# Two transformer layers on eight cores: phases over the whole sequence, replaced by an order of work by query tile

**Trace summary.** One profiled execution on the slowest core, in us unless ns is written; L12 is line 12 of the kernel. 1 busy time (PEld: TensorE's weight loads), 2 busy tenths in 40 slices (PEclk: granted clock), 3 DMA queues, 4 the chain that ended last, 5 costly groups with the idle time before them and its releaser, 6 DMA issues.

```text
span 3203.5 us, 35467 instructions; the slowest of 8 cores (3185.6 to 3203.5 us)
## 1 busy us (share of the span) xinstructions
PE 2531.5 (79%) x12456; PEld 890.8 (28%) x12456; DVE 772.2 (24%) x1042; ACT 1545.5 (48%) x1816; POOL 64.9 (2%) x122
## 2 busy tenths in 40 slices
PE   5567888788873899998848878887888774989989
PEld 1111222122221344343213322222222221434334
DVE  4542222222223021120252322223222230112110
ACT  2248999898910302302212259994999501230310
POOL 0000000000000000000000000000000000000000
PEclk9657999899996999999969989998999986999999
DMA  4000000000016624314011110001000037452531
GB/s 119 0 1 7 1 1 1 1 1 1 1 17 106 120 37 83 70 36 79 1 20 20 24 24 1 1 1 27 1 1 1 7 50 136 81 90 57 110 72 50
DMA packets 27046, 116.65 MB, mean 36 GB/s; under 512 B 2816, under 2 KB 2816, under 8 KB 17664
## 3 DMA queue, kind: packets, MB, share of 16 engines
q0 software_dynamic: 20832, 97.53, 17.7%
q1 hardware_dynamic: 3168, 8.46, 0.7%
q10 hardware_dynamic: 2880, 8.39, 0.7%
HBM read 203.50 MB, written 8.39 MB: 66 GB/s over the span
## 4 chain that ended last, share of the span: by engine, by line
PE 56%; ACT 20%; DVE 9%; issue 7%; DMA 6%; another core or an unknown queue 3%; ACTq 0%; DVEq 0%; POOLq 0%; POOL 0%
ACT POOL L450 18%; PE PS_A L552 6%; PE PS_A L400 5%; PE PS_B L552 5%; DMA POOL<-w_h 5%; PE PS_A L564 3%; PE PS_E L564 3%; PE PS_D L564 3%; PE PS_B L564 3%; PE PS_C L415 3%; PE PS_D L415 3%; PE PS_A L808 2%; PE PS_B L486 2%; PE PS_C L419 2%
## 5 line engine op out<-in xcount | busy, mean ns | idle before, releaser
L450 ACT ACTIVATE POOL<-PS_A,ebias 128x1024 bf16<-128x1024 f32 x512 | 570.5, 1114 | 111.6 <-PE PS_C L421 45.9
L450 ACT ACTIVATE POOL<-PS_B,ebias 128x1024 bf16<-128x1024 f32 x512 | 568.1, 1110 | 10.8 <-PE PS_C L421 5.3
L552 PE MATMUL PS_A<-BIG,POOL 128*128 128x512 bf16 x1024 | 253.9, 393 | 158.0 <-DMA POOL<-w_h 139.5
L598 ACT ACTIVATE BIG<-PS_A,bcols 128x512 bf16<-128x512 f32 x128 | 88.0, 687 | 532.5 <-PE PS_A L552 532.4
L400 PE MATMUL PS_A<-BIG,POOL 64*128 64x512 bf16 x512 | 193.6, 378 | 171.7 <-ACT POOL L450 166.6
L552 PE MATMUL PS_B<-BIG,POOL 128*128 128x512 bf16 x1024 | 248.2, 386 | 0.0
L400 PE MATMUL PS_B<-BIG,POOL 64*128 64x512 bf16 x512 | 193.3, 378 | 46.2 <-ACT POOL L450 17.6
L459 DVE RECIPROCAL PF<-PS_C 128x512 f32<-128x512 f32 x32 | 107.5, 3358 | 496.1 <-PE PS_C L421 496.1
L459 DVE RECIPROCAL PF<-PS_E 128x512 f32<-128x512 f32 x32 | 107.5, 3358 | 454.8 <-PE PS_E L421 454.8
L415 PE MATMUL PS_D<-POOL 128*64 128x512 bf16 x512 | 205.9, 402 | 5.9 <-ACT POOL L450 5.6
L417 PE MATMUL PS_C<-POOL 128*64 128x512 bf16 x512 | 209.7, 410 | 0.0
(11 more groups left out here) (159 smaller groups left out, 3262.7 us busy)
## 6 DMA issues: line engine op xcount, KB each, us to landing
POOL<-w_h POOLq DMA_DIRECT2D x64, 1024.0 KB, 8.5
POOL<-w_h POOLq DMA_DIRECT2D x2, 8192.0 KB, 57.7
X<-xT SPq DMA_DIRECT2D x4, 1024.0 KB, 16.4
X<-xT ACTq DMA_DIRECT2D x4, 1024.0 KB, 12.4
POOL<-wqkv_kv POOLq DMA_DIRECT2D x16, 256.0 KB, 4.5
POOL<-wqkv_q POOLq DMA_DIRECT2D x16, 256.0 KB, 3.9
yT<-X SPq DMA_DIRECT2D x16, 256.0 KB, 2.0
yT<-X ACTq DMA_DIRECT2D x16, 256.0 KB, 2.0
```

The costliest lines, as they stand in the source:

```text
L450: act.activation(pool(psb_off + (s % 2) * 1024, 1024), AB[s % 2][:, :], AF.Exp, bias=ebias[:, c:c + 1], scale=0.125).then_inc(A.e, 1)
L552: t = pe.matmul(up_bank(uc), pool(w + dc * 512 + j * 128, 128), h_of(ts, dc), start=(dc == 0), stop=(dc == NCH - 1))
L598: act.activation(BIG1[:, uc * 512:uc * 512 + 512], up_bank(uc), AF.Gelu, bias=b_col(48, uc)).then_inc(F.ge, 1)
```

**Timings so far.**

| | before |
|---|---|
| time, median of three runs | 3216.04 us |
| the profiled execution: its time / span of its slowest core | 3204.51 us / 3203.5 us |
| TensorE matmuls busy | 2531.5 us (79%), 12456 matmuls |
| ScalarE busy | 1545.5 us (48%) |
| of that the exponentials (L450, 512 and 512) | 570.5 and 568.1 us, 1114 and 1110 ns each |
| idle ahead of these exponentials | 111.6 and 10.8 us |
| VectorE busy | 772.2 us (24%) |
| reciprocals among it (L459, 32 and 32) | 107.5 and 107.5 us, 3358 ns each |
| granted TensorE clock, slowest core | 0.913 of full speed |
| HBM read | 203.50 MB |

**Task.**

```python
x = x + attn_a(layernorm(x), wq, wk, wv, fcq_w, fcq_b, ..., fco_w, fco_b)
x = x + ffn(layernorm(x), w1, b1, w2, b2)
x = x + attn_b(layernorm(x), w_qkv, w_proj, b_proj)
x = x + ffn(layernorm(x), w1, b1, w2, b2)
# x: (8, 2048, 1024) float32; 16 heads of 64 in both attentions, softmax over all 2048 keys
# attn_a: q = z @ wq @ fcq_w + fcq_b (through a width of 64; k and v alike), fco, bias
# attn_b: q, k, v from one w_qkv (1024 x 3072), w_proj, b_proj
# ffn: gelu(x @ w1 + b1) @ w2 + b2, hidden width 4096, the same weights in both layers
```

**Modification.** The engines' programs are now made from one list of units of work. A query tile u is 512 tokens; tiles 0 to 3 are the first layer's, 4 to 7 the second's. The attention of a tile is 64 slots of two steps each, and after the matmuls of each slot every engine carries out the units that the list puts there: of the tile before (projection, layernorm, feed-forward) and of the tile before that (the second layer's K, V and Q, stored to HBM). Each engine goes through the list in order.

PSUM: two score buffers of two banks, one output and one row-sum bank, and two banks (F0, F1) that all the other units share in turn. Half of X is kept in SBUF at a time, the rest goes to HBM and back. K of both layers, and V and Q of the second, are read back from HBM per head pair. w1, w2 and w_qkv are cast once from HBM to HBM at the start, and bf16 blocks of 512 KB then come through a ring of six slots, the feed-forward's anew for each tile. The sums for the layernorm take bf16 input in place of f32, V is computed in the layout that attention needs, with no transposes, and fcv and fco are multiplied together once for the first layer. The row sums' outputs are copied out of PSUM before the reciprocal.

```diff
+def fill_first():                       # slots of tile 0
+    s = [[] for _ in range(64)]
+    for c in range(1, 8):
+        spread(s, 8 * c - 8, 8 * c, ka_units(c))
+    spread(s, 1, 60, (("fvo", c, h) for c in range(8) for h in range(2)))
...
+def fill_a(v):                          # slots of tiles 1 to 3
+    u = v - 1
+    s = [[] for _ in range(64)]
+    next_q(s, v)
+    if u:
+        spread(s, 0, 4, kb_units(u - 1))
+    spread(s, 4, 8, (("proj", u, e) for e in range(8)))
+    for e in range(8):
+        s[4 + e // 2 + 1].append(("prep", 2, u, e))
+    s[10].append(("stat", 2, u))
+    spread(s, 12, 16, (("apply", 2, u, c) for c in range(8)))
+    if u:
+        spread(s, 9, 15, (("vb", u - 1, i) for i in range(8)))
+        q = list(qb_units(u - 1))
+        spread(s, 15, 18, q[:7])
+    s[18].extend(("up", u, i) for i in range(32))
+    if u:
+        s[18].extend(q[7:])
+    spread(s, 22, 58, down_units(u, 0, 32))
+    s[59].append(("stat", 3, u))
+    spread(s, 60, 64, (("apply", 3, u, c) for c in range(8)))
+    return s
...
+def fill_b(v):                          # slots of tiles 4 to 7; none for tile 4
+    u = v - 1
+    s = [[] for _ in range(64)]
+    if u < 4:
+        return s
+    carry = list(down_units(u - 1, 22, 32)) if u > 4 else []
+    spread(s, 0, 2, carry[:2])
+    spread(s, 2, 10, (("proj", u, e) for e in range(8)))
...
+    s[20].extend(("up", u, i) for i in range(32))
+    spread(s, 21, 64, down_units(u, 0, 22))
+    return s
...
+def order_of_work():
+    yield from prologue()
+    for u in range(8):
+        slots = fill_first() if u == 0 else fill_a(u) if u < 4 else fill_b(u)
+        for g in range(64):
+            yield "att", u, g // 8, g % 8
+            yield from slots[g]
+        if u == 3:
+            yield from between()        # tile 3 to its end, K/V/Q of tiles 2 and 3
+    yield from tail()                   # tile 7
...
+        def pe_program(pe):
+            for un in work:
+                kind = un[0]
+                if kind == "att":
+                    s = 2 * (64 * un[1] + 8 * un[2] + un[3])
...
+                    if s + 2 not in (512, 1024):
+                        pe_scores(pe, s + 2)
+                        pe_scores(pe, s + 3)
+                    pe_values(pe, s)
+                    pe_values(pe, s + 1)
...
+        def act_program(act):
+            for un in work:
+                kind = un[0]
+                if kind == "att":
+                    u, c, d = un[1:]
+                    for s in (2 * (64 * u + 8 * c + d), 2 * (64 * u + 8 * c + d) + 1):
...
+                        if s >= 4:
+                            act.wait_ge(s_pv, s - 3)
+                        act.wait_ge(s_s, s + 1)
...
+                elif kind in ("kb", "qb"):
+                    t0, c = un[1:]
...
+                    act.wait_ge(*freed(un))
...
+                elif kind == "up":
+                    u, uc = un[1:]
+                    act.wait_ge(*full(un))
...
+                    act.activation(chunk(HID, uc), bank(un)[:, :], AF.Gelu,
+                                   bias=b_col(48, uc)).then_inc(s_free[bank_of[un]], 1)
...
+            for n, name in enumerate(blocks):            # SyncE: the ring of weights
...
+                if n >= NSLOT:
+                    sp.wait_ge(*full(last_user[n - NSLOT]))
+                sp.dma_start(block(name), src).then_inc(s_w[n % NSLOT], 16)
```

More of the change, by code:

```diff
@@ L14 @@
 D = 1024
-NCH = 8
+QW = 512
+NT = 4
+KC = 16
 NPAIR = 8
[L17 to L21, removed]
-EPS = 1e-5
[L24 to L58, removed]
+EPS = 1e-5
+NSLOT = 6
+def prologue():
+    for c in range(8):
+        yield "prep", 1, 0, c
+    yield "stat", 1, 0
+    for t in range(NT):
+        if t + 1 < NT:
+            for c in range(8):
+                yield "prep", 1, t + 1, c
+        for c in range(8):
+            yield "apply", 1, t, c
+        if t + 1 < NT:
+            yield "stat", 1, t + 1
+        yield "zqk", t
+        yield "zv", t
+    yield from ka_units(0)
@@ new lines, in ka_units, with kb_units, qb_units, down_units @@
+def ka_units(c):
+    for t in range(NT):
+        yield "ka", c, t
+        if t:
+            yield "kan", c, t - 1
+    yield "kan", c, NT - 1
+    yield "qa", 0, c
+    yield "qan", 0, c
+def kb_units(t):
+    for c in range(8):
+        yield "kb", t, c
+        if c:
+            yield "kbn", t, c - 1
+    yield "kbn", t, 7
+def qb_units(t, lo=0):
+    for c in range(lo, 8):
+        yield "qb", t, c
+        if c:
+            yield "qbn", t, c - 1
+    yield "qbn", t, 7
+def down_units(u, lo, hi):
+    for i in range(lo, hi):
+        yield "down", u, i // 4, i % 4
+        if u < NT and i % 4 == 3:
+            yield "prep", 3, u, i // 4
@@ new lines, in spread, with next_q @@
+def spread(slots, lo, hi, units):
+    units = list(units)
+    n = len(units)
+    for i, un in enumerate(units):
+        slots[lo + i * (hi - lo) // n].append(un)
+def next_q(slots, u):
+    if u < 3:
+        for c in range(7):
+            slots[8 * c + 10].append(("qa", u + 1, c))
+            slots[8 * c + 12].append(("qan", u + 1, c))
+    if u and u <= 3:
+        slots[2].insert(0, ("qa", u, 7))
+        slots[3].insert(0, ("qan", u, 7))
+def fill_first():
[3 more added lines that the diff above has]
+    spread(s, 1, 60, (("fvo", c, h) for c in range(8) for h in range(2)))
+    s[61].append(("abias",))
+    next_q(s, 0)
+    return s
@@ new lines, in between @@
+def between():
+    yield from kb_units(2)
+    for e in range(8):
+        yield "proj", 3, e
+        yield "prep", 2, 3, e
+    yield "vb", 2, 0
+    yield "vb", 2, 1
+    yield "stat", 2, 3
+    for i in range(2, 8):
+        yield "vb", 2, i
+    for c in range(8):
+        yield "apply", 2, 3, c
+    for i in range(32):
+        yield "up", 3, i
+    yield from down_units(3, 0, 32)
+    yield "qb", 2, 0
+    yield "stat", 3, 3
+    yield from qb_units(2, 1)
+    for c in range(8):
+        yield "apply", 3, 3, c
+    yield from kb_units(3)
+    for i in range(8):
+        yield "vb", 3, i
+    yield from qb_units(3)
+    yield "bstart",
@@ new lines, in fill_b @@
+def fill_b(v):
[6 more added lines that the diff above has]
+    spread(s, 2, 10, (("proj", u, e) for e in range(8)))
+    for e in range(8):
+        s[2 + e + 1].append(("prep", 2, u, e))
+    s[11].append(("stat", 2, u))
+    spread(s, 13, 17, (("apply", 2, u, c) for c in range(8)))
+    spread(s, 10, 19, carry[2:])
+    s[20].extend(("up", u, i) for i in range(32))
+    spread(s, 21, 64, down_units(u, 0, 22))
+    return s
@@ new lines, in tail @@
+def tail():
+    u = 7
+    yield from down_units(6, 22, 26)
+    for e in range(8):
+        yield "proj", u, e
+        yield "prep", 2, u, e
+    yield from down_units(6, 26, 28)
+    yield "stat", 2, u
+    yield from down_units(6, 28, 32)
+    for c in range(8):
+        yield "apply", 2, u, c
+    for i in range(32):
+        yield "up", u, i
+    yield from down_units(u, 0, 32)
+def order_of_work():
[8 more added lines that the diff above has]
+    yield from tail()
@@ L79, in build @@
+    vb_h = nc.dram_tensor("vb_h", [8, 128, T], BF16, kind="Internal").ap()
+    qb_h = nc.dram_tensor("qb_h", [4, 8, 128, QW], BF16, kind="Internal").ap()
+    xs_h = nc.dram_tensor("xs_h", [4, 128, 4096], F32, kind="Internal").ap()
+    work = list(order_of_work())
     with ExitStack() as ctx:
@@ new lines, in build @@
+        HF = sbt("HID", [128, 8192], F32)
+        WR = sbt("WR", [128, NSLOT * 2048], BF16)
+        PRJ = sbt("PRJ", [128, 8192], BF16)
+        XN = sbt("XN", [128, 4096], BF16)
+        XN3 = sbt("XN3", [128, 4096], BF16)
+        XSQ = sbt("XSQ", [128, 4096], BF16)
+        OT = sbt("OT", [128, 2 * 4096], BF16)
+        PB = sbt("PB", [128, 4 * 1024], BF16)
+        QT = sbt("QT", [128, 4096], BF16)
+        ST = sbt("ST", [128, 4096], BF16)
+        KB = sbt("KB", [128, 3 * 2048], BF16)
+        VR = sbt("VR", [128, 2 * 2048], BF16)
@@ new lines, in build @@
+        ABIAS = sbt("ABIAS", [128, 8], F32)
+        KM = sbt("KM", [128, 32], F32)
+        KX = sbt("KX", [128, 8], F32)
+        KMB = sbt("KMB", [128, 32], F32)
+        KXB = sbt("KXB", [128, 8], F32)
+        QXA = sbt("QXA", [128, 32], F32)
+        QX = sbt("QX", [128, 32], F32)
+        EB = sbt("EB", [128, 16], F32)
+        EBB = sbt("EBB", [128, 32], F32)
+        S0 = pst("S0", [128, 1024], F32)
+        S1 = pst("S1", [128, 1024], F32)
+        SB = (S0, S1)
+        PO = pst("PO", [128, 512], F32)
@@ L138, in build @@
[L138 to L166, removed]
@@ L185, in build @@
[L185 to L207, removed]
@@ L209, in pe_layernorm @@
[L209 to L218, removed]
@@ L263, in norm_psum @@
-        def norm_psum(i):
-            return PS_D[0:1, 0:512] if i % 2 == 0 else PS_E[0:1, 0:512]
-        def norm_sq(sq_off, i):
-            return pool(sq_off if i % 2 == 0 else MB + 8192)
-        def pe_knorm(pe, A, c, sq_off):
-            for sl in range(4):
```

(257 more changed lines are left out.)

1263 lines of the change are left out of this document (558 added, 705 removed).

**Estimate beforehand.** TensorE should bound nearly everything: 1310 us of matmuls outside attention plus 920 us of steps make 2230 us; tiles 0 and 4 (84), the start (90) and stalls with layernorm chains (about 160) bring 2560 us, 8 in 10 between 2380 and 2790.

**Outcome.** New time over old: 0.9367, so faster.

The changed kernel takes 0.9367 of the time of the kernel before (95% interval 0.9232 to 0.9501): 6.3% faster, 2988.4 and 3022.84 us in its undisturbed runs. In two more of its runs four cores had a lower clock throughout; they are left out of the ratio. The forecast was 2560 us, range 2380 to 2790.

What follows compares the result with a forecast made beforehand.

Steps and rivals of the forecast that it cites:

- The direction: Whole kernel: faster by over 2% at chance 0.94, within 2% at 0.03, slower at 0.03.
- TensorE's need: Whole kernel: matmuls outside attention take 1310 us and attention's 1024 steps 920 us, sum 2230 us.
- some 5900 matmuls outside attention: Outside attention, as transposes and f32 sums go: some 5900 matmuls stay, at 0.222 us each, 1310 us.
- 0.9 us for each step: Attention: a step falls from 1.01 us to 0.9 us as two are taken together; 920 us for 1024.
- The 139.5 us of waits for weights: TensorE's 139.5 us of weight waits should shrink, since loads run ahead through six slots.
- the term for stalls: Added to TensorE's 2230 us: tiles 0 and 4, 84 us; start, 90 us; ordered waits with layernorm chains, about 160 us.
- The start: Loading and first layernorm, before the tiles: 90 us added.
- Tiles 0 and 4: Tiles with little work beside attention, still bound by the exponentials: 256 x 0.33 = 84 us added.
- The ordered waits: Exponentials queue behind units in ScalarE's list and TensorE waits for them; with the layernorm chains about 160 us.
- The mechanism of ScalarE's list: Exponentials wait until an earlier-listed unit's matmuls end, then TensorE waits: some 2.2 us in 10 to 16 slots per tile.
- The slower side that was named: Ordered waits and two PSUM banks stop overlap in most slots: about 3230 us; slower was given 0.03.

**Why the prediction was wrong in size and right in direction.**

**The main cause.** The kernel became 6.3% faster, and not 20%, mostly because the gain of the work's new order was eaten by in-order waits. ScalarE goes through one list; a unit's activation that waits for its matmuls holds back exponentials whose scores are ready, and TensorE then waits for these. With the exponentials put one slot ahead in ScalarE's list, and nothing else changed, the kernel took 2737 us in place of about 3005 (ratios 0.852 and 0.9367 to the kernel before). The 6.3% that remained may well come from elsewhere: taking the attention's steps in pairs with four buffers, done alone in the kernel before, gave 3.9% (3203 to 3080 us). In the changed kernel a tile of bare attention takes 136 us where it took 150; what the pairs are worth there in tiles with units was not tested.

**The direction and TensorE's need were right.** The prediction held TensorE to need 2230 us: some 5900 matmuls outside attention at 0.222 us, and 0.9 us for each step. On core 1, whose trace has every matmul, TensorE is busy 2340.0 us in the changed kernel, and 2227.2 us with ScalarE's list reordered. That this comes so close is in part luck: 6064 matmuls stay outside attention, and a step takes about 0.8 us. (This is an estimate: two steps and a unit of eight matmuls take 3.36 us where nothing waits, and the eight at 0.22 us make 1.76 of them.) The 139.5 us of waits for weights, which were to shrink, did vanish; no run has isolated what that alone was worth.

**The step that failed is the term for stalls.** The prediction gave 90 us to the start, 84 to tiles 0 and 4, and 160 to ordered waits and layernorm chains, 334 us in all; TensorE stands still 648.5 us. The start took less (64.8 us). Tiles 0 and 4 took 198.3 us, nearly all in tile 0. The ordered waits were the largest miss: in the six tiles with units beside the attention TensorE stands still 312.4 us, and 73.1 us more between the layers and at the end. The mechanism of ScalarE's list was named, with 2.2 us in 10 to 16 slots of each tile, but its size was wrong. With that list reordered the 312.4 us fall to 162.6.

The sum also held no price for a lower clock. In tile 2 the first 18 slots, with most of K, V and Q, took 172 us at a mean granted clock of 0.81, and 108 us at 0.94 with ScalarE's list reordered (a mix of the two levels, 1.2 and 2.4 GHz). Where the granted clock is 0.50, the weight loads of such a unit start 0.43 us apart (at 834.12, 834.54 and 834.97 us), in place of 0.22 us at 1.00. Reordering the list took 144 us of idle time and 113 us of busy time away. The squares for the layernorms hold ScalarE back as well: it waited 222.4 us in all for the sums that they read, and 105.1 us with its list reordered.

The Trainium skill, page "TensorE: Matmul & The Clock Gate", in the table of specifications at its head, calls the queues of ScalarE, VectorE and GpSimd strictly first-in, first-out. The trace agrees: two exponentials with ready scores started at 839.38 us, behind an activation that waited for TensorE until 838.89 us.

**Two waits were not foreseen.** In the first layer's first tile the K of the fourth pair reuses a buffer whose store stood behind the casts of the weights in GpSimd's queue: one wait of 94 us on VectorE, and with it on TensorE and ScalarE. With these stores issued by SyncE alone changed, the kernel took 2901 us (ratio 0.9056), and the tile 241 us in place of 331. In the same tile, the norms for the next pair's bias stood behind the running pair's normalisation on VectorE, whose reciprocal alone takes 3.35 us: 67 us of waiting in seven pieces. With all three waits gone (ScalarE's list, the stores, and the units for these norms moved two slots earlier) the kernel took 2616 us, 56 us over the forecast. So the forecast was near what this order of work can give, and missed what this list of it gave.

**Overlap gained less than assumed.** The prediction took it that putting units between the steps is the gain. With all units of a tile in one slot, and no exponentials beside most of them, the kernel took 2820 us, 192 us less than spread as the change has them. Bare attention leaves TensorE little room: 63.97 of 80 us are busy. With the three waits gone, a spread tile takes 14 to 23 us less than that burst; the burst was not run with ScalarE's list reordered, so even this is not shown to be the spreading alone. The slower side that was named (about 3230 us, no overlap at all) did come true in part: the spreading as it stands gained nothing over the burst, yet the kernel was faster than before. That the paired steps and the weights ahead of time made that difference is argued here, not shown.

**What to carry to other kernels.**

When one list of work drives several in-order engines, each engine needs its own order: what feeds the bottleneck and is ready goes ahead of what still waits for the bottleneck. Before spreading work between steps, see how busy the bottleneck already is in the bare steps: here one burst was better than a spread with ordered waits. Taking two attention steps together, with buffers for both, won 123 us in the kernel before with no overlap of phases at all. Bulk transfers early in a kernel should not share a queue with a store that frees a buffer.

**What was not expected of the hardware.**

In this kernel stops cost TensorE more than their length. On core 1 the matmuls of the changed kernel were busy 113 us longer than with ScalarE's list reordered, for the same 12208 matmuls, and the mean granted clock of the core was 0.905 against 0.941. As there are two levels, core 1 was at the lower one for about 568 us of the changed kernel, (1 - 0.905) x 2 x 2988.5, and for about 322 us with the list reordered; at the upper one it was for some 2420 and 2410 us. So nearly all of the time won was time at the lower level. And two exponentials in a row on ScalarE take 2.11 us though one takes 1.11 us: in the kernel before a tile's 128 kept ScalarE busy for 137 us, with paired steps alone for 132 us.
